# Attention and MLP layer: projections first in each slot, value chains inside block 0, and the normalized input transposed by the DMA

**Trace summary.** The page is one execution under the profiler, slowest core; times in us unless marked ns, Lnnn a source line. Parts: engine busy times, 40 slices in busy tenths (PEclk is TensorE's granted clock), DMA queues, the critical chain, the costliest instruction groups (busy, mean ns, idle before and its releaser), DMA issues.

```text
span 1730.1 us, 25923 instructions; the slowest of 8 cores (1686.0 to 1730.1 us)
## 1 busy us (share of the span) xinstructions
PE 1585.9 (92%) x8832; PEld 842.9 (49%) x8832; DVE 619.9 (36%) x1079; ACT 607.5 (35%) x1350; POOL 247.8 (14%) x405
## 2 busy tenths in 40 slices
PE   6578888888888897399999999999999999999999
PEld 3256666666665664144444444444444444444444
DVE  4276666666666667221111111121111121111121
ACT  5367777777777777211011010010010110110110
POOL 2144433344432323100000000000000000000000
PEclk9979989999999998699999999999999999999999
DMA  9847787778843323495210300300300300300101
GB/s 263 192 106 145 139 147 137 137 149 144 146 97 89 74 64 85 134 321 129 84 38 6 116 1 13 109 1 23 100 1 25 97 1 37 85 1 37 61 1 49
DMA packets 205632, 155.01 MB, mean 90 GB/s; under 512 B 170960, under 2 KB 170960, under 8 KB 204352
## 3 DMA queue, kind: packets, MB, share of 16 engines
q1 hardware_dynamic: 202624, 132.37, 28.4%
q0 software_dynamic: 2880, 20.98, 8.8%
HBM read 115.34 MB, written 69.21 MB: 107 GB/s over the span
## 4 chain that ended last, share of the span: by engine, by line
PE 58%; SPq 0%; DMA 0%; DVE 0%; issue 0%; DVEq 0%
PE pG L767 19%; PE pU L775 19%; PE pD L790 19%; SPq L720 0%; DMA wus<-d_wu 0%; DVE xy L823 0%; SPq L734 0%; DVEq L822 0%
## 5 line engine op out<-in xcount | busy, mean ns | idle before, releaser
L804 ACT ACTIVATE sg<-pG 128x512 bf16<-128x512 f32 x192 | 114.6, 597 | 835.1 <-PE pG L767 835.1
L767 PE MATMUL pG<-x2T,wgs 128*128 128x512 bf16 x1536 | 364.5, 380 | 23.0 <-DMA wus<-d_wu 23.0
L775 PE MATMUL pU<-x2T,wus 128*128 128x512 bf16 x1536 | 363.6, 380 | 0.0
L790 PE MATMUL pD<-wds,hT 128*128 128x512 bf16 x1536 | 332.8, 379 | 0.0
L816 DVE TENSOR_TENSOR hT<-sg,pU 128x512 bf16<-128x512 bf16 x192 | 132.1, 688 | 554.7 <-PE pU L775 554.7
L767 PEld LDWEIGHTS pG<-x2T,wgs 128*128 128x128 bf16 x1536 | 150.5, 98 | 205.4 <-issue 25.1
L775 PEld LDWEIGHTS pU<-x2T,wus 128*128 128x128 bf16 x1536 | 150.6, 98 | 182.1 <-issue 1.6
L790 PEld LDWEIGHTS pD<-wds,hT 128*128 128x128 bf16 x1536 | 150.3, 98 | 181.2
L331 POOL TENSOR_TENSOR aa<-ee,rc 128x512 bf16<-128x512 bf16 x128 | 132.4, 1035 | 373.9 <-DVE rc L665 373.9
L558 ACT ACTIVATE ee<-pS,nm 128x128 bf16<-128x128 f32 x512 | 146.0, 369 | 69.5 <-DVE nm L653 68.8
L653 DVE TENSOR_REDUCE nm<-pS 128x4 f32<-128x512 f32 x128 | 88.2, 690 | 178.6 <-PE pS L420 177.3
(11 more groups left out here) (49 smaller groups left out, 949.6 us busy)
## 6 DMA issues: line engine op xcount, KB each, us to landing
xt<-x SPq DMA_DIRECT2D x32, 512.0 KB, 6.6
d_x<-xt SPq DMA_DIRECT2D x32, 512.0 KB, 4.5
xy<-d_x SPq DMA_DIRECT2D x32, 512.0 KB, 7.2
y<-xy SPq DMA_DIRECT2D x32, 512.0 KB, 2.6
d_v<-vn SPq DMA_DIRECT2D x64, 128.0 KB, 3.4
vg<-d_v SPq DMA_DIRECT2D x32, 256.0 KB, 7.3
d_xn<-xn SPq DMA_DIRECT2D x32, 256.0 KB, 5.3
d_wg<-wg POOLq DMA_DIRECT2D x24, 256.0 KB, 6.4
```

Source lines behind the costliest of these rows:

```text
L767: mm = t.matmul(pG[h % 2][:], wg[:, h * 1024 + j * 128:h * 1024 + (j + 1) * 128], x2T[s % 2][:, j * 512:(j + 1) * 512], start=(j == 0), st ...
L775: mm = t.matmul(pU[h % 2][:], wu[:, h * 1024 + j * 128:h * 1024 + (j + 1) * 128], x2T[s % 2][:, j * 512:(j + 1) * 512], start=(j == 0), st ...
L790: mm = t.matmul(pD[k % 4][:], hT[:, h * 512 + tb * 128:h * 512 + (tb + 1) * 128], wd[:, h * 1024 + half * 512: h * 1024 + (half + 1) * 512 ...
L804: a.activation(sg[i % 2][:], pG[i % 2][:], AF.Silu, bias=0.0, scale=DEQ).then_inc(s_sl, 1)
```

**Starting point.**

- time, median of 3 runs: 1732.75 us (1732.06 to 1734.5)
- profiled execution, its own time: 1731.73 us
- its span, slowest core: 1730.1 us (cores: 1686.0 to 1730.1)
- TensorE busy: 1585.9 us, 92%
- VectorE busy: 619.9 us, 36%
- ScalarE busy: 607.5 us, 35%
- GpSimd busy: 247.8 us, 14%
- `ee<-pS,nm` (exp of a slot, four on ScalarE): 369 ns each
- `xn2<-xt` and `xn<-xt` (normalize a tile, ScalarE): 1228 and 1242 ns between 200 and 640 us
- `aa<-ee,rc` (GpSimd, one a slot): 1035 ns
- 1 MB transposing transfer `x2T<-d_xn`, issue to landing: 11.0 us, median of 8
- last matmul of the attention phase ends, first of the MLP starts: 706.2 us, 729.2 us

**Reference program.**

```python
def attn(x, Wq, Wk, Wv, Wfc):          # H = 16, hd = 64, dm = 1024
    Q = (x @ Wq.T).reshape(b, s, h, hd)
    K = (x @ Wk.T).reshape(b, s, h, hd)
    V = (x @ Wv.T).reshape(b, s, h, hd)
    scores = jnp.einsum('bshd,bstd->bsht', Q, K) / math.sqrt(hd)
    attn = jax.nn.softmax(scores, axis=-1)
    out = jnp.einsum('bsht,bstd->bshd', attn, V).reshape(b, s, dm)
    return out @ Wfc.T

def ffn(x, w_gate, w_up, w_down):      # int32 weights times 1/127, hidden 3072
    h = silu(x @ (w_gate / 127).T) * (x @ (w_up / 127).T)
    return h @ (w_down / 127).T

x = x + attn(layernorm(x), ...)
x = x + ffn(layernorm(x), ...)
```

**Change tried.** In each slot TensorE now does the Q or K chains first, then the scores, the V and output chains, and the values (of slot `n - 3`) last. V chains of tiles 1 to 3 move from ahead of slot 0 into slots 1 to 6. From tile 4 on `xn` is stored to DRAM and loaded back into `xnT` by a transposing transfer, so that the identity matmuls and the VectorE copy are left for tiles 0 to 3 only. The second normalize goes from ScalarE to GpSimd in four parts, one a slot. The order on ScalarE and VectorE is changed to match, and the copy of the mask rows is issued by GpSimd, not SyncE.

```diff
@@ -175,6 +176,15 @@
                 m, left = divmod(n - shift, 4)
                 return m if left == 0 and 0 <= m < NM else None
 
+            def v_work(n):
+
+                b, i = divmod(n, 8)
+                if 1 <= n <= 6:
+                    return (n + 1) // 2, (n + 1) % 2
+                if 1 <= b <= NB - 2 and i % 2 == 0:
+                    return 2 * (b + 1) + i // 4, i // 2 % 2
+                return None
+
...
@@ -228,26 +238,48 @@
                                      src[:, c // 2, (c % 2) * 1024:(c % 2 + 1) * 1024]
                                      ).then_inc(s_stg[k % 9], 16)
 
+                    def store_xn(m):
+                        sy.wait_ge(s_xn, m + 1)
+                        if m >= 6:
+                            sy.wait_ge(s_xns[m % 2], 16 * (m // 2 - 2))
+                        sy.dma_start(d_xn1[m * 128:(m + 1) * 128, :], xn[m % 2][:]
+                                     ).then_inc(s_xns[m % 2], 16)
+
+                    def load_xnT(m):
+                        b = m // 2
+                        sy.wait_ge(s_xns[m % 2], 16 * (b - 1))
+
+                        sy.wait_ge(s_v, 4 * (b - 1))
+                        sy.wait_ge(s_qk, 16 + 8 * max(b - 3, 0))
+                        if m >= 6:
+                            sy.wait_ge(s_xtl[m % 2], 16 * (b - 2))
+                        sy.dma_start_transpose(
+                            cols(xnT, 128, 0, 4096, (b % 2) * 256 + (m % 2) * 128,
+                                 [[512, 8], [1, 128]]),
+                            d_xn1[m * 128:(m + 1) * 128, :]).then_inc(s_xtl[m % 2], 16)
+
                     for m in range(4):
                         load_x(m)
                     for k in range(24):
                         load_weight(k)
-                        if k == 15:
-                            sy.wait_ge(s_mask, 2)
-                            for t_ in (qb, kb):
-                                sy.dma_start(cols(t_, 8, 64, 8192, 1024, [[1024, 7], [1, 1024]]),
-                                             cols(t_, 8, 64, 8192, 0, [[0, 7], [1, 1024]])
-                                             ).then_inc(s_mrow, 16)
                     for m in range(4, 6):
                         load_x(m)
                     sy.wait_ge(s_const, 2)
-                    for m in range(4):
-                        store_v(m)
-                        load_v(m)
+                    store_v(0)
+                    load_v(0)
                     for n in range(LAST):
                         m = tile_at(n, -24)
                         if m is not None and m >= 6:
                             load_x(m)
+                        m = {2: 4, 4: 5}.get(n, tile_at(n, -18))
+                        if m is not None:
+                            store_xn(m)
+                        m = {3: 4, 5: 5}.get(n, tile_at(n, -16))
+                        if m is not None and m >= 4 and n not in (0, 4):
+                            load_xnT(m)
+                        if n in (3, 5, 7):
+                            store_v((n - 1) // 2)
+                            load_v((n - 1) // 2)
                         m = tile_at(n, -5)
                         if m is not None and m >= 4:
                             store_v(m)
@@ -259,9 +291,9 @@
                             sy.wait_ge(s_x1, 2 * (m + 1))
                             sy.dma_start(d_x1[m * 128:(m + 1) * 128, :], xt[m % XBUF][:]
                                          ).then_inc(s_x1s[m % XBUF], 16)
-                        m = tile_at(n, 13)
+                        m = tile_at(n, 15)
                         if m is not None:
-                            sy.wait_ge(s_xn2, m + 1)
+                            sy.wait_ge(s_xn2, 4 * (m + 1))
                             if m >= 2:
                                 sy.wait_ge(s_x2s[m % 2], 16 * (m // 2))
...
@@ -299,9 +331,16 @@
 
                     def norm2(m):
                         g.wait_ge(s_st2, m + 1)
+                        chained(g.tensor_scalar(ve2[:], mv2[m % 2][:, 1:2], EPS, None, ALU.add))
+                        chained(g.tensor_tensor(rs2[:], ve2[:], nhalf[:], ALU.pow))
                         if m >= 2:
-                            g.wait_ge(s_xn2, m - 1)
-                        rstd(mv2[m % 2], ve2, rs2[m % 2], nr2[m % 2]).then_inc(s_rs2, 1)
+                            g.wait_ge(s_x2s[m % 2], 16 * (m // 2))
+
+                    def apply2(m, q):
+                        part = slice(256 * q, 256 * (q + 1))
+                        g.tensor_scalar(xn2[m % 2][:, part], xt[m % XBUF][:, part],
+                                        mv2[m % 2][:, 0:1], rs2[:], ALU.subtract, ALU.mult
+                                        ).then_inc(s_xn2, 1)
 
...
@@ -319,6 +358,11 @@
                     for m in range(4):
                         norm1(m)
                     g.memset(vg[:], 0.0).then_inc(s_const, 1)
+                    g.wait_ge(s_mask, 2)
+                    for t_ in (qb, kb):
+                        g.dma_start(cols(t_, 8, 64, 8192, 1024, [[1024, 7], [1, 1024]]),
+                                    cols(t_, 8, 64, 8192, 0, [[0, 7], [1, 1024]])
+                                    ).then_inc(s_mrow, 16)
                     g.wait_ge(s_castd, 18)
                     for q in range(4):
...
@@ -333,12 +377,16 @@
                                 ee[k % 3][:].rearrange("p (g c) -> p g c", g=4),
                                 cols(rc[k % 4], 128, 0, 4, 0, [[1, 4], [0, 128]]),
                                 ALU.mult).then_inc(s_sc, 1)
-                        m = tile_at(n, -16)
+                        m = {0: None, 1: 4, 2: 5}.get(n, tile_at(n, -20))
                         if m is not None and m >= 4:
                             norm1(m)
                         m = tile_at(n, 11)
                         if m is not None:
                             norm2(m)
+                        for q in range(4):
+                            m = tile_at(n, 11 + q)
+                            if m is not None:
+                                apply2(m, q)
                         if 8 <= n < 80:
                             cast_weight(n - 8)
...
@@ -453,10 +501,10 @@
                         if u % 2 == 0:
                             t.wait_ge(s_castd, 6 + u)
                         first_chain(8 + u, wk, u)
+                    t.wait_ge(s_castd, 16)
+                    v_chain(0, 0)
                     t.wait_ge(s_castd, 20)
-                    for m in range(4):
-                        v_chain(m, 0)
-                        v_chain(m, 1)
+                    v_chain(0, 1)
                     t.wait_ge(s_mrow, 32)
                     t.wait_ge(s_mask, 2)
                     for n in range(LAST):
@@ -466,24 +514,22 @@
                         w = (wq, wk)[i % 2]
                         c = i // 2 * 2
                         if ahead and i == 0:
-                            t.wait_ge(s_te, 2 * (b + 2))
+                            t.wait_ge(s_xtl[0], 16 * b)
+                            t.wait_ge(s_xtl[1], 16 * b)
+                        if ahead:
+                            chain(u, w, c, 0, (b + 1) % 2)
+                            chain(u, w, c + 1, 1, (b + 1) % 2)
                         if n < NS:
                             scores(n)
-                        m = tile_at(n, -14)
-                        if m is not None and m >= 4:
-                            transposes(m)
-                        if ahead:
-                            chain(u, w, c, 0, (b + 1) % 2)
-                        if 0 <= n - 3 < NS:
-                            values(n - 3)
-                        if ahead:
-                            chain(u, w, c + 1, 1, (b + 1) % 2)
-                        if ahead and i % 2 == 0:
-                            v_chain(2 * (b + 1) + i // 4, i // 2 % 2)
+                        work = v_work(n)
+                        if work is not None:
+                            v_chain(*work)
                         for half, shift in ((1, 9), (0, 7)):
                             m = tile_at(n, shift)
                             if m is not None:
                                 out_chain(m, half)
+                        if 0 <= n - 3 < NS:
+                            values(n - 3)
...
@@ -521,19 +567,13 @@
 
                     def apply1(m):
                         a.wait_ge(s_rs1, m + 1)
-                        if m >= 2:
+                        if 2 <= m < 6:
                             a.wait_ge(s_t, m - 1)
+                        if m >= 6:
+                            a.wait_ge(s_xns[m % 2], 16 * (m // 2 - 2))
                         a.activation(xn[m % 2][:], xt[m % XBUF][:], AF.Identity,
                                      bias=nr1[m % 2][:], scale=rs1[m % 2][:]
                                      ).then_inc(s_xn, 1)
-
-                    def apply2(m):
-                        a.wait_ge(s_rs2, m + 1)
-                        if m >= 2:
```

(107 more changed lines are left out.)

**Predicted.** TensorE was taken to set the attention phase's pace, stopping every four slots for transposes, with ScalarE and VectorE near their limit once these go. Sum: 1732 - 95 + 20 - 15 = 1642 us, range 1600 to 1700 us.

**After the run.** Change in run time: -2.8%.

| | before | after |
|---|---|---|
| time, median | 1732.4 us (4 runs, 1730.13 to 1734.5) | 1684.16 us (4 runs, 1681.82 to 1686.82) |
| ratio | | 0.9722, 95% interval 0.9702 to 0.9742 |
| span of the profiled execution | 1730.1 us | 1681.5 us |

The kernel is 48 us faster, inside the forecast range and 42 us short of the forecast. In some runs of these kernels the cores of one die ran at a lower granted clock; all ratios here leave such runs out, and a time given without a ratio is that of a profiled run outside this state. In the table the span is cut at the starts of the score matmuls, which name the slots.

What follows compares the result with a forecast made beforehand.

Steps and rivals of the forecast that it cites:

- A stop costs 4.2 us and 28 of them go, at most 118 us: Attention phase, TensorE: each transpose costs about 4.2 us in wait, matmuls and lower clock; removing 28 gives at most 118 us.
- ScalarE and VectorE would hold four slots at 16.5 us, leaving 95 us: Attention slots: ScalarE and VectorE come near their limit, so four slots take 16.5 us; gain 3.4 us x 28 = 95 us.
- 20 us off for late transfers while casts are issued: Until weight casts end: four slots ask for about 19 us of DMA, 3 us of it new; late transfers cost 20 us.
- The strongest way to a slower kernel: Slots 8 to 79: DMA queues saturate, tiles and V land late, TensorE waits every slot; 5.5 us a slot, ending at 1760 us.
- The start gives 15 us net: Start: six of eight V chains leave from ahead of slot 0, slots 0 to 7 grow; net gain 15 us.
- The barrier and the MLP stay as they are: After attention: the barrier and the MLP phase were forecast to stay unchanged.

**Why the prediction was right in direction and 42 us too good.**

The main cause of the gain: TensorE no longer waits for ScalarE. Before, it stopped every four slots for a tile that ScalarE normalized too late, and a stop cost 2.1 us of idle time, 0.6 us of transposes and then matmuls at 1.2 GHz. Where nothing else is in the way, in slots 80 to 119, 40 slots went from 196.3 to 156.9 us, which is 3.92 us each. With nothing but the normalize one slot earlier in the kernel before, the waits for the tile were gone, but TensorE then waited for other results of ScalarE, and these slots took 183.4 us; the rest came with the new order and the second normalize on GpSimd. The transposing transfers earned little of it: with the new order and TensorE transposing, these slots took 161.4 us. The main cause of the shortfall: in slots 8 to 79, where 72 transfers convert the MLP weights, the round trip of every tile comes on top of the casts (DMA share 1.03 over these slots, and SyncE issues for 310 of their 353 us), and TensorE waits 43.4 us in eight places for a transposed tile, with slow matmuls behind each. Moving those casts behind the last slot took these slots from 353.0 to 287.2 us and the waits to 1.1 us. With the casts spread over 120 slots the whole kernel took 0.9388 of the time of before, against 0.9722.

- **A stop costs 4.2 us and 28 of them go, at most 118 us.** Right in size: 26 of the 28 lie in slots 8 to 119, and with the casts out of the way slots 8 to 79 fell by 366.5 - 287.2 = 79 us where 18 stops times 4.2 us are 76 us. The transposes themselves did not have to go for it: with TensorE transposing in the new slot order a transpose took 0.44 us and the kernel 1638.05 us, faster than with the transposing transfers.
- **ScalarE and VectorE would hold four slots at 16.5 us, leaving 95 us.** This step failed, to the good side. Undisturbed slots take 3.92 us, 15.7 us for four; in slots 80 to 119 TensorE is idle for 0.7 us in all, so neither engine held it up.
- **20 us off for late transfers while casts are issued.** This is the term that missed most: slots 8 to 79 take 353.0 us and not 72 x 3.92 = 282 us, which is 71 us. 43.4 us of it are the waits for the tile, some 6 us other idle time, and some 21 us slower matmuls (TensorE is busy for 303.2 us of these slots, where 72 undisturbed slots are 282 us). The new traffic was not far off: 3.6 us of DMA a tile on the core shown, 4.4 us as the median of the cores, and not 3 us. What failed is the price put on the excess. The forecast itself had 19 us of demand in 15.7 us, a ratio over 1, and still called the loss 20 us. Had it let the demand set the length, four slots would take about 19 us and 72 of them 342 us; they took 353.0 us. With demand and length read after the change it is 11.0 us of own traffic and 7.5 us for four casts in 15.7 us, and 19.6 us measured, so the demand is a lower bound and not the whole of it.
- **The strongest way to a slower kernel: transfers crowd in slots 8 to 79, and a slot grows to 5.5 us.** The mechanism came and was weaker: a slot there took 4.90 us, with waits at eight block starts and not in every slot.
- **The start gives 15 us net.** It gave 4.4 us. Slot 0 came 23.1 us earlier, as the V chains left, but slots 0 to 7 grew by 18.7 us. The six V chains that moved into them are 11.3 us even at the higher clock. ScalarE's list has the normalize of tile 4 ahead of slot 1's exp and the V eviction, and it waits for statistics that VectorE begins only in slot 0. In the timeline after:

```profile
64.97 1.24 ACT L574 ACTIVATE xn<-xt,nr,rs 128x1024 bf16<-128x1024 f32 x1 [4.03 <-POOL nr L323]
66.11 1.12 ACT L614 ACTIVATE ee<-pS,nm 128x128 bf16<-128x128 f32 x4
67.11 0.60 ACT L557 CAST vn<-pV 128x512 bf16<-128x512 f32 x1
...
67.85 3.38 PE L437 MATMUL pV<-wvs,xnT 128*128 128x512 bf16 x8 [5.78 <-ACT vn L557]
```

 TensorE idles 5.78 us here and 15.1 us in all of slots 0 to 7, and four of the six V chains in them run at 1.2 GHz (3.4 to 3.6 us, not 1.89 us). No run was made with another order here, so this cause is read from the trace only.
- **The barrier and the MLP stay as they are.** The MLP does (1000.9 and 1000.8 us). The way into it doesn't: 8.8 us were lost from slot 120 on, 4.4 of them ahead of the last attention matmul, for which the cause stays open. Behind it GpSimd's four parts of the last normalize follow each other where ScalarE needed one short instruction. After, and then before:

```profile
656.64 4.83 POOL L341 TENSOR_SCALAR xn<-xt,mv,rs 128x256 bf16<-128x256 f32 x4 [0.24 <-POOL rs L335]
...
668.75 5.24 SPq L753 DMA_TRANSPOSE x2T<-d_xn  x1
```

```profile
710.50 1.24 ACT L534 ACTIVATE xn<-xt,nr,rs 128x1024 bf16<-128x1024 f32 x1 [4.79 <-POOL nr L291]
...
717.54 5.57 SPq L720 DMA_TRANSPOSE x2T<-d_xn  x1
```

 From the last attention matmul's end to the first transfer of the MLP it is 15.4 us after (653.3 to 668.75) and 11.3 us before (706.2 to 717.54). The normalize ends 8.2 us behind that matmul after and 5.5 us before, which is 2.6 of the 4.1 us.

In sum, the stretches (to slot 0, slots 0 to 7, 8 to 79, 80 to 119, 120 to the last attention matmul, and to the MLP) give -23.1 + 18.7 - 13.5 - 39.4 + 4.4 + 4.4 = -48.5 us, and the spans differ by 48.6 us. Against the forecast the misses had opposite signs. Slots 8 to 119 at 3.92 us each would have given 123 us, where the forecast had 88 us for the 26 stops in them: 35 us to the good. The crowded slots cost 51 us more than forecast (71 for 20), the first eight slots and what stands ahead of them 17 us (4.4 us gained, where 15 us and two stops of 3.4 us were forecast), and the end 9 us. That leaves the 42 us. The time fell into the range in part because the first of these offset the rest, which is luck.

The Trainium skill, DMA: Bandwidth & Descriptors, section "Issuing engines are not separate DMA queues", says that transfers of all issuing engines end on the same 16 DMA engines and interleave. The runs agree with that: transfers that GpSimd issues made those of SyncE late, with 43.4 us of waits against 1.1 us once the casts stood behind the last slot.

**What to carry to other kernels.**

Add up the DMA time that each stage asks for (share times length), put the new traffic on top, and divide by the new, shorter length. In the runs here a ratio of 1.18 or 1.08 came with some 40 us of waits in 72 slots and a stage 6 to 11% longer than the demand; at 0.96 the waits were 2.4 us. Compare shares over the same slots, as a window in us covers other work in a faster kernel. Where TensorE idles ahead of a cheap operation, first try to produce its operand earlier; here, together with the new order, that kept the transposes at 0.44 us each and needed no traffic. Work moved off the critical engine inside a loop can come back at the loop's ends, where nothing hides it.

**What the runs showed of the hardware.**

- SyncE's own issuing becomes slow where the DMA engines are full. The same store in the changed kernel, while casts are issued and behind them (median 2.02 us of 18 in slots 8 to 79, 0.60 us of 10 in slots 80 to 119; with the casts moved behind the last slot 0.61 us in slots 8 to 79). The longest single issue took 14.23 us:

```profile
278.50 14.23 SPq L245 DMA_DIRECT2D d_xn<-xn  x1
...
312.83 5.08 SPq L292 DMA_DIRECT2D d_x<-xt  x1
...
498.75 0.60 SPq L292 DMA_DIRECT2D d_x<-xt  x1
```

- GpSimd normalizes 256 columns in 1.23 us, ScalarE 1024 columns in 1.24 us: four times the time per column. In slots 80 to 119 TensorE waited for nothing of GpSimd's; it showed only at the end. The Trainium skill, GPSIMD Engine Reference, section "Engine selection", calls GpSimd's one-input operations roughly line-rate; for this one, with a subtract and a multiply by per-row operands and f32 in and bf16 out, the trace says otherwise (4.8 ns a column; VectorE's statistics, another one-input operation on f32, take 0.69 us for 512 columns, 1.3 ns each).
- A transposing load of 256 KB took 1.4 us more of DMA time than a plain one into the same places (shares of 0.69 and 0.60 over 16.0 us), 2.2 us as the median of the cores; the store and a plain load together take 2.2 us by either reading.
